# A graph layer on one core: smaller chunks of the sorted edge rows, three a step instead of two, in a loop body of twelve steps instead of six

## The chip, the core and the metric

The kernel runs on one core of one Trainium2 chip. The metric is the device time of one execution in microseconds; each kernel's time is the median of several executions. The engines are named as in the profile: PE (TensorE; PEld is its weight loads), DVE (VectorE), ACT (ScalarE), POOL (GpSimd) and SP (SyncE, which here only starts DMAs). A letter q behind an engine's name (DVEq, SPq) marks what its sequencer does itself: register arithmetic, semaphore waits, branches, loads of registers.

## What is computed

One message-passing layer over 12,500 atoms and 212,500 edges, then a residual and a layer norm. Cut to what matters:

```
h    = x @ W_in                                      # 12500 x 128
Wij  = ssp(edge_attr @ W_f1 + b_f1) @ W_f2 + b_f2    # 212500 x 128, ssp = softplus - log 2
x_ij = h[dst] * Wij * edge_weight                    # gathered by dst, which is sorted
agg  = segment_sum(x_ij, src, 12500)                 # added up by src, which is not sorted
out  = ssp(agg @ W_o1 + b_o1) @ W_o2 + b_o2
y    = layernorm(x + out)
```

All of it is float32; `h` is kept as three bfloat16 parts.

## The kernel before

**Edges.** The edges are worked on in 416 groups of 512 (`GROUP`), four tiles of 128 each, numbered by `group(i, c)`. For each group PE, ACT and DVE make the 512 messages (`filter_in`, `pick_rows`, `filter_out` on PE; abs, exp, ln and the edge weight on ACT; `pick_step`, `ssp_step`, `msg_step` on DVE). The messages must be added up by `src`, so they are sorted first: DVE finds for each edge its place (`rank_step`, four times a group, and `slot_step`), and POOL writes each tile of 128 messages to these places in a DRAM table `slots` (`scatter`, four indirect DMAs a group, line 485). `slots` holds the rows ordered by block of 128 atoms.

**Regions and chunks.** The groups are split into three regions (`REGION_ENDS`), each with its own part of `slots`. Once all groups of a region have landed, its rows are read back in chunks of 512 places: a chunk is one DMA of SP into a buffer `chunk` (`load_chunk`, line 407; `value_load` at line 399 reads the chunk's first row from a table `first_i` into a register of SP). Every block of atoms begins a new chunk, so a region of g groups has g + 100 chunks, 716 in all. For a chunk DVE makes a one-hot matrix of 128 x 512 (`hot_step`, line 1040), PE multiplies the chunk by it, tile by tile (`add_chunk`, line 666), into one of two PSUM banks, and DVE adds the 128 x 128 result to a column block of `agg_t` (`sum_step`, line 1071). The column is in a register that `read_cols` (line 1056) fills from the table `sum_col`.

**Order of the work.** Nothing is scheduled by a tool. Each engine runs a function `edge_step(i, c)` over the steps c, in the order in which its lines stand. A step works on one group, as long as there are groups, and from step 169 on (one past `FIRST`, the end of the first region) also on two chunks. Edge steps end at 415; the chunks go on to step 526. So there are four stages: groups alone (steps 0 to 168), groups with chunks (169 to 415), chunks alone (416 to 479), and chunks with output batches (`OUT_FROM`, step 480 on), in which every second step also takes one of 25 batches of 512 atoms through the last two products and the layer norm (`out_first`, `out_second`, `out_ssp`, `residual`, `rstd_step`). Engines meet through semaphores: a DVE sum waits for PE's product of the chunk (`chunk_mm`), PE's product waits for the one-hot (`hot_done`) and for the sum two chunks back (`sum_done`), and SP waits before it overwrites a chunk buffer.

**Loops.** `over_edges` writes the steps of a stage as a loop `Fori` whose body holds `UNROLL` = 6 steps, and writes out without a loop the steps between the stages (where a region ends, or an engine's lead would cross it). Inside the loop over groups with chunks, `read_cols` reads the twelve columns of an iteration at once, near its start; in the steps outside loops it reads two a step. All steps from 480 on are outside loops.

## Time and profile before

| | us |
|---|---|
| median of 3 runs | 2763.39 (2760.87 to 2764.34) |
| the profiled execution | 2757.57 |
| its span, first to last instruction | 2755.7 |
| DVE busy in the span | 2342.4 (85%) |
| PE busy | 2113.9 (77%) |
| POOL busy | 1705.3 (62%) |
| ACT busy | 1445.9 (52%) |

The profile is of one execution. Busy shares are means over all four stages, whose limits differ, so they are read stage by stage. A row of the timeline gives the start, the duration and the instruction, and in brackets the idle time of that engine just before it with what ended it. Durations of neighbours on DVE overlap a little: what one instruction costs in a row of others is the distance from its start to the next one's.

### The profile page before, as it was taken

To read this page: it belongs to the slowest core of one execution; us is meant where nothing else is said; L and a number is where in the kernel's file an instruction comes from. 1 tells how busy PE (TensorE), PEld (TensorE's weight loads), DVE (VectorE), ACT (ScalarE), POOL (GpSimd) and SP (SyncE) were. 2 spreads that over 40 slices of the span, in tenths; PEclk is the share of its full clock that TensorE was granted. 3 is DMA by queue.
4 is the path that set the end of the run, shared out by engine and by line. 5 is a ranking of instruction groups with operands and counts; after the bars stand their busy time and mean duration, and the time that the engine had idled before them with its cause. 6 is when DMAs were issued, how large, how long until landed. Compare 5 with 4: busy or idle time off the path is not lost.

```text
span 2755.7 us, 73574 instructions
## 1 busy us (share of the span) xinstructions
PE 2113.9 (77%) x16068; PEld 1716.7 (62%) x16068; DVE 2342.4 (85%) x8639; ACT 1445.9 (52%) x3604; POOL 1705.3 (62%) x1720
## 2 busy tenths in 40 slices
PE   4666677666666768888888888888888888777886
PEld 4544455444444557777777777777777777666775
DVE  6687777777777779999999999999999999766886
ACT  1556666666666655555555555555555555000454
POOL 4177777777777767777777777777777777200000
PEclk9788888988888889999999999999999999999998
DMA  4623333332333356666666666666766666677664
GB/s 150 215 86 99 98 96 94 98 98 92 97 98 97 94 149 187 187 190 187 188 188 189 187 188 193 194 187 186 190 188 187 187 189 177 173 191 196 194 199 133
DMA packets 237858, 435.20 MB, mean 158 GB/s; under 512 B 48844, under 2 KB 76436, under 8 KB 237668
## 3 DMA queue, kind: packets, MB, share of 16 engines
q1 hardware_dynamic: 179776, 309.51, 43.0%
q0 software_dynamic: 56256, 120.64, 12.1%
q10 hardware_dynamic: 1739, 4.09, 0.4%
q8 instruction: 31, 0.51, 0.1%
q14 instruction: 56, 0.45, 0.1%
HBM read 303.95 MB, written 130.09 MB: 158 GB/s over the span
## 4 chain that ended last, share of the span: by engine, by line
DVE 34%; issue 28%; POOL 16%; PE 8%; DMA 7%; DVEq 5%; ACT 1%; SPq 0%; POOLq 0%; ACTq 0%
POOL slots L485 16%; DVE rank_all L1019 8%; DVE arena L996 6%; DVE next_slot L1022 5%; DVE agg_t L1071 4%; PE ps L666 3%; DMA arena<-slots 3%; DVE arena L1040 3%; DMA slots<-arena,row_idx 3%; DVE arena L1008 2%; DVE row_idx L1031 1%; PE ps L694 1%; DVE pick_bits L987 1%; DVEq L1040 1%; DVEq L1056 1%
## 5 line engine op out<-in xcount | busy, mean ns | idle before, releaser
L485 POOL DMA_INDIRECT slots<-arena,row_idx x1664 | 1661.9, 999 | 640.6 <-issue 511.2
L666 PE MATMUL ps<-arena 128*128 128x128 f32 x5728 | 779.6, 282 | 274.1 <-DVE agg_t L1071 274.1
L666 PEld LDWEIGHTS ps<-arena 128*128 128x128 f32 x5728 | 689.0, 192 | 343.7 <-DVE arena L1040 264.8
L797 ACT ACTIVATE arena<-ps,cut_sb 128x128 f32<-128x128 f32 x1664 | 475.6, 368 | 407.7 <-PE ps L641 403.3
L1019 DVE SCALAR_TENSOR_TENSOR rank_all<-ramp_sb,hi_f,next_slot 128x104 f32<-128x104 f32 x1664 | 536.8, 323 | 64.0 <-DVE row_idx L1031 30.3
L1040 DVE SCALAR_TENSOR_TENSOR arena<-arena,block_low,ramp_sb 128x512 f32<-128x512 f32 x716 | 535.6, 748 | 57.4 <-DMA arena<-slots 50.0
L1022 DVE SCALAR_TENSOR_TENSOR next_slot<-ramp_sb,hi_f,next_slot 128x104 f32<-128x104 f32 x1664 | 540.1, 325 | 0.2
L653 PEld LDWEIGHTS ps<-w_f_sb,arena 128*128 128x128 f32 x3328 | 475.3, 206 | 53.7 <-issue 14.7
L653 PE MATMUL ps<-w_f_sb,arena 128*128 128x128 f32 x3328 | 475.6, 290 | 0.0
L618 PE MATMUL ps<-rbf_in,w_f_sb 128*128 128x512 f32 x832 | 467.0, 645 | 6.9 <-DMA rbf_in<-rbf_t 6.9
L651 PE MATMUL ps<-bias,ones 128*128 128x512 bf16 x416 | 168.4, 405 | 288.7 <-DVE arena L996 288.7
L651 PEld LDWEIGHTS ps<-bias,ones 128*128 128x128 bf16 x416 | 40.8, 98 | 546.2 <-DVE arena L996 474.0
L641 PE MATMUL ps<-h_win,pick_bits 128*128 128x128 bf16 x4992 | 380.1, 231 | 0.0
L641 PEld LDWEIGHTS ps<-h_win,pick_bits 128*128 128x128 bf16 x4992 | 346.0, 105 | 8.8 <-DMA h_win<-h_parts 1.4
L771 ACT ACTIVATE arena<-ps 128x512 f32<-128x512 f32 x416 | 251.4, 604 | 164.7 <-PE ps L618 164.7
L996 DVE SCALAR_TENSOR_TENSOR arena<-ps,arena 128x512 f32<-128x512 f32 x416 | 286.7, 689 | 43.9 <-ACT arena L787 42.9
L787 ACT ACTIVATE arena<-arena,half_sb 128x512 f32<-128x512 f32 x416 | 300.2, 722 | 13.5
L1008 DVE TENSOR_TENSOR arena<-ps,arena 128x512 f32<-128x512 f32 x416 | 284.8, 685 | 10.6 <-PE ps L653 10.1
L779 ACT ACTIVATE arena<-arena 128x512 f32<-128x512 f32 x416 | 262.3, 630 | 13.3
L808 ACT COPY arena<-src_f 128x4 f32 (+1 forms) x416 | 78.4, 188 | 328.7 <-DMA slots<-arena,row_idx 328.4
L528 POOL DMA_DIRECT2D out<-rbf_in x25 | 13.6, 545 | 372.6 <-ACT rbf_in L845 372.6
L1071 DVE TENSOR_TENSOR agg_t<-agg_t,ps 128x128 f32 x716 | 202.7, 283 | 45.0 <-DVE agg_t L1071 22.9
(109 smaller groups left out, 1121.0 us busy)
## 6 DMA issues: line engine op xcount, KB each, us to landing
arena<-slots SPq DMA_DIRECT2D x716, 264.0 KB
dst_rep_bits<-dst SPq DMA_DIRECT2D x208, 256.0 KB
slots<-arena,row_idx POOLq DMA_INDIRECT x1664
h_win<-h_parts SPq DMA_DIRECT2D x208, 96.0 KB
rbf_in<-rbf_t SPq DMA_DIRECT2D x208, 84.0 KB
h_parts<-agg_t SPq DMA_DIRECT2D x25, 384.0 KB, 3.4
x_in<-x_cols SPq DMA_DIRECT2D x25, 256.0 KB, 4.0
x_in<-x_rows SPq DMA_DIRECT2D x25, 256.0 KB, 3.7
```

Of the source, the lines that this page charges most:

```text
L485: nc.gpsimd.indirect_dma_start(out=slots, out_offset=bass.IndirectOffsetOnAxis(ap=row_idx[:, c % RING, q:q + 1].bitcast(u32), axis=0), in_ ...
L618: nc.tensor.matmul(ps_z[:, c % 2, :], w_f1_sb[:, :], rbf_in[:, section_slot(c), half * GROUP:(half + 1) * GROUP], start=True, stop=True).t ...
L641: last = nc.tensor.matmul(ps_h[:, c % 2, q * FEAT:(q + 1) * FEAT], lhs, rhs, start=(t == 0), stop=(t == PARTS - 1))
L653: last = nc.tensor.matmul(ps_w[:, c % 2, q * FEAT:(q + 1) * FEAT], act1[:, c % 2, q * P:(q + 1) * P], w_f2_sb[:, :], start=False, stop=(q ...
L666: last = nc.tensor.matmul(ps_c[:, turn(c, r, 2), 0:P], chunk[:, turn(c, r, CHUNK_BUFS), t, 0:FEAT], one_hot[:, turn(c, r, ONE_HOTS), t, :] ...
L797: last = nc.scalar.activation(h_cut[:, c % 2, q, :], ps_h[:, c % 2, q * FEAT:(q + 1) * FEAT], ACT.Copy, scale=cut_sb[:, ds(group(i, c) * T ...
L996: nc.vector.scalar_tensor_tensor(out=act1[:, c % 2, :], in0=ps_z[:, c % 2, :], scalar=0.0, in1=yz[:, c % 2, :], op0=ALU.max, op1=ALU.add). ...
L1008: nc.vector.tensor_tensor(ring[:, c % RING, :, 0:FEAT], ps_w[:, c % 2, :].rearrange("p (q f) -> p q f", q=4), h_cut[:, c % 2, :, :], ALU.m ...
L1019: nc.vector.scalar_tensor_tensor(out=rank_all[:, :], in0=ramp_sb[:, 0:BLOCKS], scalar=hi_f[:, ds(tile, 1)], in1=next_slot[:, region(i, c), ...
L1022: nc.vector.scalar_tensor_tensor(out=next_slot[:, region(i, c), :], in0=ramp_sb[:, 0:BLOCKS], scalar=hi_f[:, ds(tile, 1)], in1=next_slot[: ...
L1040: nc.vector.scalar_tensor_tensor(out=one_hot[:, turn(c, r, ONE_HOTS), :, :], in0=chunk[:, slot, :, FEAT].unsqueeze(2).to_broadcast([P, TIL ...
L1071: nc.vector.tensor_tensor(agg_t[:, ds(col, P)], agg_t[:, ds(col, P)], ps_c[:, turn(c, r, 2), 0:P], ALU.add).then_inc(sum_done, 1)
```

## The change

A chunk has 256 places (`CHUNK_SLOTS`) instead of 512, in two tiles instead of four. A region of g groups has 2g + 100 chunks, 1132 in all. Three chunks belong to a step (`CHUNKS_PER_GROUP`), with 18 chunk buffers instead of 6 and 9 one-hot buffers instead of 4. The regions are 158, 134 and 124 groups long instead of 168, 132 and 116, so chunks begin at step 159 and end in step 536, and outputs begin at step 506 and come three in four steps. `UNROLL` is 12. SP reads the first rows of up to twelve chunks by one load (`read_firsts`), DVE the columns of up to twelve in several loads an iteration (`read_cols`, now called twice a step). The tables of chunks are made region by region in more steps of the first stage. In the last stage `act1` is written in another order, so that PE's `out_second` reads contiguous columns, and the batch's parts on each engine stand one or two steps closer.

```diff
-UNROLL = 6
+UNROLL = 12
-REGION_ENDS = (168, 300, GROUPS)
+REGION_ENDS = (158, 292, GROUPS)
+CHUNK_TILES = 2
+CHUNK_SLOTS = CHUNK_TILES * P
-REGION_CHUNKS = [g + OUT_BLOCKS for g in REGION_GROUPS]
+REGION_CHUNKS = [g * (GROUP // CHUNK_SLOTS) + OUT_BLOCKS for g in REGION_GROUPS]
-CHUNKS_PER_GROUP = 2
-CHUNK_BUFS, ONE_HOTS = 6, 4
+CHUNKS_PER_GROUP = 3
+CHUNK_BUFS, ONE_HOTS = 18, 9
...
+            def read_firsts(i, c):
+                steps = 1 if isinstance(i, int) else {0: 2, 2: 4, 6: 4, 10: 2}.get(c + 3, 0)
+                ks = [(c + j, r) for j in range(steps) for r in range(CHUNKS_PER_GROUP)]
...
-                first = sp.value_load(first_i[0:1, ds(k, 1)], min_val=0, max_val=(GROUPS + REGIONS - 1) * GROUP)
...
-                             slots[ds(first, GROUP), :].rearrange("(p t) f -> p (t f)", t=TILES_PER_GROUP)).then_inc(
+                             slots[ds(first, CHUNK_SLOTS), :].rearrange("(p t) f -> p (t f)", t=CHUNK_TILES)).then_inc(
...
-                for t in range(TILES_PER_GROUP):
+                for t in range(CHUNK_TILES):
...
-                                            act1[:, slot, :].rearrange("f (p k) -> f k p", k=4)[:, k, :], w_o2_sb[:, :],
+                                            act1[:, slot, k * P:(k + 1) * P], w_o2_sb[:, :],
...
-                    in0=chunk[:, slot, :, FEAT].unsqueeze(2).to_broadcast([P, TILES_PER_GROUP, P]),
+                    in0=chunk[:, slot, :, FEAT].unsqueeze(2).to_broadcast([P, CHUNK_TILES, P]),
...
+                if isinstance(i, int):
+                    start, n = (c - 1, 1), 3 if first else 0
+                else:
+                    start, n = (c - first, 0), {0: 12 * first, 11: 0 if first else 1}.get(c, 12 if c % 4 == 3 and not first else 0)
...
             def edge_step(i, c):
                 rank_step(i, c + 1, 0)
+                read_cols(i, c, 1)
+                sum_step(i, c - 1, 1)
                 hot_step(i, c + 1, 0)
-                read_cols(i, c - 1)
-                sum_step(i, c - 1, 0)
                 rank_step(i, c + 1, 1)
-                sum_step(i, c - 1, 1)
+                sum_step(i, c - 1, 2)
                 pick_step(i, c + 2)
+                read_cols(i, c, 0)
                 msg_step(i, c)
+                sum_step(i, c, 0)
                 rank_step(i, c + 1, 2)
                 hot_step(i, c + 1, 1)
                 ssp_step(i, c + 1)
                 rank_step(i, c + 1, 3)
+                hot_step(i, c + 1, 2)
                 slot_step(i, c + 1)
                 table_step(i, c)
-                residual(0, out_batch(i, c, 4))
-                rstd_step(0, out_batch(i, c, 6))
+                residual(0, out_batch(i, c, 3))
+                rstd_step(0, out_batch(i, c, 5))
                 out_ssp(0, out_batch(i, c, 1))
```

What DVE's program holds in the middle of a step of the loop with groups and chunks, before (`rank_all` and `next_slot` are the two halves of `rank_step`, `arena<-arena,block_low,ramp_sb` is the one-hot, `agg_t` the sum, `pick_bits` is `pick_step`; ISA and REGISTER_ALU rows are the sequencer's):

```order
L1040 ISA
L1040 SCALAR_TENSOR_TENSOR arena<-arena,block_low,ramp_sb 128x512
L1071 ISA
L1071 TENSOR_TENSOR agg_t<-agg_t,ps 128x128
L1016 REGISTER_ALU
L1019 ISA
L1019 SCALAR_TENSOR_TENSOR rank_all,slot_f<-ramp_sb,hi_f,next_slot 128x104
L1022 SCALAR_TENSOR_TENSOR next_slot<-ramp_sb,hi_f,next_slot 128x104
L1071 ISA
L1071 TENSOR_TENSOR agg_t<-agg_t,ps 128x128
L987 ISA
L987 TENSOR_SCALAR pick_bits<-dst_rep_bits,base_lane 128x512
```

The same place after the change, in a step that holds a load of twelve columns (lines 1027 and 1030 are 1019 and 1022 of before, 1081 is 1071, 995 is 987, 1016 is `msg_step`):

```order
L1024 REGISTER_ALU
L1027 ISA
L1027 SCALAR_TENSOR_TENSOR rank_all,slot_f<-ramp_sb,hi_f,next_slot 128x104
L1030 SCALAR_TENSOR_TENSOR next_slot<-ramp_sb,hi_f,next_slot 128x104
L1081 ISA
L1081 TENSOR_TENSOR agg_t<-agg_t,ps 128x128
L995 TENSOR_SCALAR pick_bits<-dst_rep_bits,base_lane 128x512
L1066 REGISTER_ALU
L1066 TENSOR_LOAD sum_col
L1016 TENSOR_TENSOR arena<-ps,arena 128x4x128
L1081 ISA
L1081 TENSOR_TENSOR agg_t<-agg_t,ps 128x128
```

A third sum has come in behind the message product, and in this step a register load stands ahead of that product. Two of twelve steps have such a load of twelve here, one has a load of one, and the first step of the body has one of twelve behind its first `next_slot`; before, there was one load of twelve in six steps, behind a one-hot. This loop's body counts 194 instructions on DVE in such a listing before and 433 after (PE 184 and 347, SP 112 and 181, ACT 90 and 176, POOL 33 and 63); the listing leaves out waits that are instructions of their own.

SP's program in the loop of chunks alone, before (two chunks; each has its own register load):

```order
L399 ISA
L399 TENSOR_LOAD first_i
L399 ISA x2
L407 ISA
L407 DMA arena<-slots 128x528
L399 ISA
L399 TENSOR_LOAD first_i
L399 ISA x2
L407 ISA
L407 DMA arena<-slots 128x528
```

And after (the first three chunks of the six or twelve that one load serves; line 422 is 407 of before):

```order
L405 TENSOR_LOAD first_i
L420 REGISTER_ALU
L422 ISA
L422 DMA arena<-slots 128x264
L420 REGISTER_ALU
L422 ISA
L422 DMA arena<-slots 128x264
L420 REGISTER_ALU
L422 ISA
L422 DMA arena<-slots 128x264
```

The load and its two register steps have gone from between the DMAs, and each DMA brings half as much.

## Rows read from the trace of the kernel before

**Rows 1.** Busy time by engine in four stages; behind PEclk the DMA share and GB/s:

```profile
300.00:900.00 600.00, 401.87 (x2697) 285.95 (x2695) 451.32 (x1879) 371.19 (x942) 457.34 (x469) 0.87 0.32 96
1100.00:2300.00 1200.00, 1029.77 (x8512) 859.94 (x8510) 1160.49 (x4368) 697.07 (x1746) 880.85 (x873) 1.00 0.68 188
2400.00:2500.00 100.00, 71.55 (x568) 65.72 (x567) 68.89 (x141) 0.00 (x0) 0.00 (x0) 1.00 0.71 190
2570.00:2720.00 150.00, 127.08 (x817) 111.84 (x817) 129.26 (x421) 72.63 (x170) 9.99 (x19) 1.00 0.69 199
```

**Rows 2.** Groups by line from 300 to 900 us, POOL's scatter:

```profile
L485 POOL DMA_INDIRECT slots<-arena,row_idx x469 | 457.6, 976 | 143.0 <-issue 128.0 <-DVE arena L1008 13.7 <-ACT arena L808 1.2
```

**Rows 3.** Message products by stage: duration min/median/max, first and last start:

```profile
L1008 DVE TENSOR_TENSOR arena<-ps,arena x168: 671/684/693, 123.0 to 981.8; 128x512 f32<-128x512 f32 x168
...
L1008 DVE TENSOR_TENSOR arena<-ps,arena x246: 671/686/695, 1009.5 to 2354.5; 128x512 f32<-128x512 f32 x123
```

**Rows 4.** Timeline of DVE inside the loop with groups and chunks:

```profile
1541.49 0.75 DVE L1040 SCALAR_TENSOR_TENSOR arena<-arena,block_low,ramp_sb 128x512 f32<-128x512 f32 x1
1542.15 0.28 DVE L1071 TENSOR_TENSOR agg_t<-agg_t,ps 128x128 f32 x1
1542.35 0.32 DVE L1019 SCALAR_TENSOR_TENSOR rank_all<-ramp_sb,hi_f,next_slot 128x104 f32<-128x104 f32 x1
...
1542.59 0.32 DVE L1022 SCALAR_TENSOR_TENSOR next_slot<-ramp_sb,hi_f,next_slot 128x104 f32<-128x104 f32 x1
1542.83 0.28 DVE L1071 TENSOR_TENSOR agg_t<-agg_t,ps 128x128 f32 x1
1543.03 0.35 DVE L987 TENSOR_SCALAR pick_bits<-dst_rep_bits,base_lane 128x512 bf16<-128x512 int16 x1
```

**Rows 5.** Timeline of DVE just behind the loop's branch:

```profile
1524.49 0.33 DVE L1019 SCALAR_TENSOR_TENSOR rank_all<-ramp_sb,hi_f,next_slot 128x104 f32<-128x104 f32 x1 [0.51 <-DVE row_idx L1031]
...
1526.09 0.29 DVE L1071 TENSOR_TENSOR agg_t<-agg_t,ps 128x128 f32 x1 [0.37 <-issue]
```

**Rows 6.** DVE's column loads: twelve columns in the loop, two outside loops:

```profile
L1056 DVEq TENSOR_LOAD <-sum_col x16: 846/852/970, 1128.1 to 1624.3; - x16
...
L1056 DVEq TENSOR_LOAD <-sum_col x37: 522/527/534, 2577.2 to 2723.2; - x37
```

**Rows 7.** Chunks alone: one-hots from 2365 to 2545 us, DVE's waits in 100 us:

```profile
L1040 DVE SCALAR_TENSOR_TENSOR arena<-arena,block_low,ramp_sb x126: 746/752/755, 2365.9 to 2544.5; 128x512 f32<-128x512 f32 x126
...
DVE arena L1040 <- DMA arena<-slots: 18.7, 29, 0.9
DVE agg_t L1071 <- DVE agg_t L1071: 7.2, 35, 0.2
```

**Rows 8.** SP's register load for one chunk, 2444.4 to 2445.75 us:

```profile
L399 SPq FUSED_REGOPS  x3: 51/51/152, 2444.4 to 2445.7; - x3
...
L399 SPq SEQ_ASSERT  x1: 18/18/18, 2445.0 to 2445.0; - x1
```

**Rows 9.** Output stage: residuals by start, and one in DVE's timeline:

```profile
L1157 DVE TENSOR_TENSOR arena<-ps,x_in x19: 692/692/692, 2574.1 to 2720.4; 128x512 f32<-128x512 f32 x19
...
2615.09 0.69 DVE L1157 TENSOR_TENSOR arena<-ps,x_in 128x512 f32<-128x512 f32 x1 [0.42 <-PE ps L694]
```

**Rows 10.** Branches, and DVE waits that are instructions of their own:

```profile
L712 PEldq COMPARE_BRANCH  x1: 3476/3476/3476, 2738.0 to 2738.0; - x1
...
L321 DVEq COMPARE_BRANCH  x72: 50/56/69, 247.3 to 2541.9; - x72
...
L1068 DVEq EVENT_SEMAPHORE  x715: 21/21/21, 1008.4 to 2732.3; - x179
```

**Rows 11.** All DMA queues with traffic from 1070 to 1688 us:

```profile
q1 hardware_dynamic: 50078, 85.81, 55.2%
q0 software_dynamic: 14366, 30.37, 13.1%
```

**Rows 12.** A queue with traffic besides those, from 1688 to 1790 us:

```profile
q14 instruction: 11, 0.09, 0.3%
```

More of the change, by code:

```diff
@@ L118, in gnn_program @@
         ones_f = sb("ones_f", [P, P], f32)
-        ARENA = 13488
+        ARENA = 13760
         arena = sb("arena", [P, ARENA], f32)
@@ L312, in over_edges @@
                     if r == 0:
-                        first = 3
+                        first = 2
                 else:
```

155 lines of the change are left out of this document (75 added, 80 removed).

## The prediction

> **What bounds the kernel now.** I read the table of stages first, since the mean over the span mixes four of them. With groups alone (300 to 900 us) DVE is busy 75% and PE 67%; with groups and chunks (1100 to 2300) DVE is busy 97%; with chunks alone 69%; with the outputs 86% [rows 1]. So each stage has a pace of its own, and I look for it in the groups by line, the timeline and the waits.
>
> Groups alone: 168 message products in 858.8 us between the first and the last start, 167 steps of 5.14 us [rows 3]. POOL has 469 scatters in 600 us, 1.28 us each, four a group: 5.12 us, with hardly a wait for DVE (13.7 us of 600) [rows 2]. POOL is the pace here.
>
> Groups with chunks: 246 products in 1345.0 us, 5.490 us a step [rows 3]. DVE's timeline has no gap inside a step: one-hot to sum 0.66 us, sum to rank 0.20, one half of a rank to the next instruction 0.24, sum to pick 0.20 [rows 4]. Gaps stand only at the loop's edge: 0.51 us behind the branch and 0.37 behind the load of twelve columns [rows 5], once in six steps. DVE is the pace.
>
> Chunks alone: 126 one-hots from 2365.9 to 2544.5, so 178.6/62.5 = 2.86 us a step of two. DVE waits 18.7 us in 100 for chunks to land [rows 7]. One chunk takes SP 1.3 us from one register load to the next (2444.4 to 2445.7), of which the load and its checks are about 0.6 (up to the assert at 2445.0) [rows 8]; twice that is 2.6 of the 2.86. SP, not DVE, is most of the pace.
>
> Outputs: 19 residuals from 2574.1 to 2720.4, 8.13 us a batch of two steps and four chunks; DVE waits only 0.42 us in one, for PE's product at line 694 [rows 9].
>
> **The change, part by part.**
>
> *Half-size chunks on DVE.* The trace has no one-hot of 256. The pitch of a DVE instruction is a fixed part and a part by length: a rank half of 104 elements takes 0.24 us, the one-hot of 512 takes 0.66 [rows 4], so 408 elements cost 0.42 and 256 elements should cost 0.24 + 152 x 0.42/408 = 0.40. Its bounds are 0.33 (half of 0.66) and 0.66 (nothing saved); I take 0.40, since both known rows are a 32-bit three-operand instruction with a scalar by pointer. The sum keeps its 0.20. A step pays 3 x (0.40 + 0.20) = 1.80 instead of 2 x (0.66 + 0.20) = 1.72: 0.06 to 0.08 more, and takes in 768 places instead of 1024. All told DVE's chunk work goes from 716 x 0.86 = 616 us to 1132 x 0.60 = 679.
>
> *Column loads.* A load of twelve holds DVE's sequencer 0.85 us, of two 0.53 [rows 6]. In the old loop one such load stands behind a one-hot, which covers all but 0.37 us of it. In the new body one stands behind a `next_slot` (0.24 long), so some 0.8 shows; two stand behind `pick_step`, where the sequencer is ahead by perhaps half a microsecond, so 0.4 each; the load of one shows 0.1. That is 1.7 us in twelve steps instead of 0.75. Bounds: nothing (all covered) and 3 x 1.0. Against it stands one branch gap of 0.51 fewer. Net per twelve steps: 0.06 x 12 + 0.95 - 0.51 = 1.1 to 1.2, 0.09 a step: 5.58.
>
> *Fewer groups alone, more with chunks.* The first stage loses 10 steps of 5.14: -51.4. The passage between the stages (981.8 to 1009.5) I leave as it is: its stall waits for the last scatter to land. Then 255 steps of 5.58 = 1422.9 instead of 1345.0: +77.9. Together +26.5.
>
> *The loop body of twelve steps.* A taken branch costs DVE 0.056 us in 72 loops' edges, but PE's branch at 2738.0, whose target lies far ahead in code that had not run, took 3.48 us [rows 10]. And the queue that brings instructions is silent while the loops run: from 1070 to 1688 only two data queues have traffic [rows 11], while the written-out steps from 1688 to 1790 bring eleven packets on it [rows 12]. So an engine keeps a loop's body once it has it, and pays 3.4 us where a branch's target is not kept. The longest body that DVE keeps is 194 listed instructions plus the waits that are instructions of their own (one for nearly each sum [rows 10]), 240 by my estimate; the new body is 433 plus about 120. Whether 550 are kept, no row can show. Bounds for each taken branch: 0 and 3.4 us. I take the upper one: a body 2.3 times as long as any that DVE is seen to keep is more likely past the end of the store than not, and the first page of it is then gone when the branch comes. Nothing can cover it, as DVE has no slack in this stage. There are 17, since the two loops run 10 and 9 iterations: 17 x (3.4 - 0.05) = +57. In the first stage DVE has a quarter of its time free, in the third the body is short (165 listed): nothing there.
>
> The Trainium skill ("Runtime: NRT & Kernel Launch", section on instruction fetch mechanics) says that an engine holds 512 instructions, TensorE 2048, and that a taken branch to a page not held waits for its DMA. By it DVE's new body misses at every edge, PE's does not, and the sum is the one with the 57 us; no run so far shows the limit.
>
> *Chunks alone.* SP: one chunk costs 1.3 - 0.6 = 0.7, three 2.1, and a share of four loads in twelve steps, about 0.2: 2.3 a step. DVE: two sums with 0.22 behind them, one sum waiting for the sum before (0.20 + 0.29 of its own duration = 0.49; such waits are the 7.2 us in 35 cases [rows 7]), three one-hots of 0.40: 2.13; the loads and the branch show about 3.1 us in twelve steps, 0.26. DVE is the pace with 2.39, SP just behind. The first chunk of the last region must wait for the last scatter as now, and its one-hot stands in DVE's step 418 now (2365.9 [rows 7]) and 419 then. From there it is 62 steps of 2.86 to the first output step now, 177.3 us, and 87 of 2.39 then, 207.9: +30.5. Bounds for the step are 2.1 (loads covered) and 2.9 (as now).
>
> *Outputs.* A batch still has four chunks: 4 x (0.66 - 0.40) = 1.04 less on DVE; PE's contiguous `act1` should remove the 0.42; fewer steps per batch save about 0.15 of waiting between sums, and the loads, now at the head of a step, cost 0.2 more. 8.13 becomes 6.7, over the 24 intervals of 25 batches: 24 x 1.4 = -34.
>
> **The sum**, against the profiled execution of 2757.6 (span 2755.7): +26.5 + 57 + 30.5 - 34 = +80, 2837.6. The median of the runs, 2763.4, is 5.8 above that execution, so 2843.
>
> **Rivals.**
>
> *The body is kept.* Then no branch costs more than now, and +23 remains: 2786 by the median. For it: PE already keeps a body of 184 listed rows, of which most are matmuls with a weight load each. Against: the store has an end, and the DVE body more than doubles. The page named above speaks against it.
>
> *The small one-hot costs half.* This is the one that ends faster. It needs the body kept and the 256-wide one-hot at half of 0.66, 0.33 instead of 0.40: 0.07 x 1132 = 79 us less, 2707. It ends faster than before from +23 - 28.5 on, a price of 0.40 - 28.5/1132 = 0.375 or less. Against it is the rank's 0.24 us at 104 elements [rows 4], which by the half rule would be 0.13.
>
> *A DMA row costs by its number, not its size.* A chunk's 128 rows are half as long. Chunks alone show a DMA share of 0.71 at 2.86 us a step [rows 1], 2.03 us of DMA work for two chunks. By bytes three small ones are 1.5 us, under DVE's 2.39; by number 3.05, and that is the pace: 87 x 0.66 = 57 us more, 2900. With groups the share of 0.68 of 5.49 us would grow by 1.0 us and still stay under the step. No row separates the two prices; the stage is slower only where the price comes to more than 2.39 us for three chunks, over half of the way from 1.5 to 3.05.
>
> **Chances and range.** 0.66 for the forecast, 0.22 for the kept body, 0.06 for the half-price one-hot or another gain of its size, 0.06 for the DMA rows. The forecast's own spread is the branch (3.0 to 4.2 us each: 17 x 0.6 = 10), the loads (10) and the two late stages (15): 2815 to 2868. The range goes down over the kept body, whose own spread is 2765 to 2803, and a little above: 2772 to 2870. A change within 0.2% (5.5 us) is what a measurement of this kernel cannot tell from none. Faster 0.07, same 0.04 (the low edge of the kept body), slower 0.89.
>
> **What the profile after would show.** One-hots of 256 at a pitch of 0.40. Steps with groups and chunks of 5.58 without the edges. At each end of the loop's body on DVE a branch of over 3 us, and packets of the instruction queue all through 1000 to 2300 us; if that queue is silent there, the 57 us are wrong. DVE waiting hardly at all for chunks after the last group. Residuals 6.7 us apart. The forecast fails if the body is kept, or if DVE's loads are covered where I let them show.

## The result: 2.8% slower, and the profile after

| | before | after |
|---|---|---|
| median, us | 2763.39 | 2839.81 |
| fastest and slowest | 2760.87 to 2764.34 | 2836.31 to 2848.93 |
| profiled execution: time, span | 2757.6, 2755.7 | 2836.3, 2834.5 |

The ratio is 1.028, with a 95% interval of 1.026 to 1.031. The forecast was 2843 in a range of 2772 to 2870. The total is right to 3 us. None of its four terms is: they miss by 8 to 21 us each, and the misses cancel. The rows of after by stage, to be laid beside [rows 1] (busy time of PE, PEld, DVE, ACT and POOL; then the granted clock, the DMA share and GB/s):

```profile
300.00:900.00 600.00, 404.13 (x2704) 292.11 (x2702) 448.82 (x1881) 370.99 (x942) 456.99 (x470) 0.85 0.33 97
1100.00:2300.00 1200.00, 967.21 (x7299) 754.59 (x7297) 1132.12 (x4588) 665.86 (x1672) 870.93 (x837) 0.97 0.55 158
2430.00:2600.00 170.00, 135.38 (x819) 110.52 (x820) 131.70 (x411) 0.00 (x0) 0.00 (x0) 0.97 0.63 170
2650.00:2800.00 150.00, 105.17 (x536) 80.61 (x536) 116.16 (x435) 70.73 (x164) 9.28 (x17) 0.86 0.41 123
```

With groups and chunks, DVE was busy 1160 of 1200 us and is now busy 1132, at a stage that got slower: it idles where it had no slack. The message products give the paces (duration min/median/max, first and last start; beside [rows 3]):

```profile
L1016 DVE TENSOR_TENSOR arena<-ps,arena x158: 671/683/692, 120.9 to 920.5; 128x512 f32<-128x512 f32 x158
```
```profile
L1016 DVE TENSOR_TENSOR arena<-ps,arena x255: 671/672/693, 953.3 to 2407.2; 128x512 f32<-128x512 f32 x128
```

The span's +78.8 us splits at three points: the last message product (2354.5, now 2407.2) gives +52.7 for all steps with groups; from there to the first output product on PE (2546.3, now 2637.7) it is 191.8 against 230.5, +38.7; the rest is 209.4 against 196.8, -12.6.

**Where DVE idles with groups and chunks.** DVE's timeline at one edge of the loop's body (start, duration, then in brackets the idle time before it and its releaser; "issue" means that nothing visible was waited for):

```profile
1193.16 0.47 DVE L1048 SCALAR_TENSOR_TENSOR arena<-arena,block_low,ramp_sb 128x256 f32<-128x256 f32 x1
1193.56 0.15 DVE L1039 CAST row_idx<-slot_f 128x4 int32<-128x4 f32 x1
1196.58 0.33 DVE L1027 SCALAR_TENSOR_TENSOR rank_all<-ramp_sb,hi_f,next_slot 128x104 f32<-128x104 f32 x1 [2.87 <-issue]
...
1197.95 0.29 DVE L1081 TENSOR_TENSOR agg_t<-agg_t,ps 128x128 f32 x1 [0.79 <-issue]
1198.28 0.48 DVE L1048 SCALAR_TENSOR_TENSOR arena<-arena,block_low,ramp_sb 128x256 f32<-128x256 f32 x1
1198.68 0.32 DVE L1027 SCALAR_TENSOR_TENSOR rank_all<-ramp_sb,hi_f,next_slot 128x104 f32<-128x104 f32 x1
```

The gap is 2.87 us where [rows 5] have 0.51, once in twelve steps. From 1000 to 2410 us there are 17 such gaps, of 2.69 to 3.86 us (total, times, longest):

```profile
DVE rank_all L1027 <- issue: 54.5, 17, 3.9
```

The last two rows of the timeline also show the small one-hot's pitch, 0.40 us. The branch itself is short; the time passes behind it (all nine such branches between 1100 and 1680 us, of the rows of the loop's line):

```profile
L324 DVEq COMPARE_BRANCH  x9: 60/63/68, 1124.2 to 1677.0; - x9
```

And the queue that was silent in [rows 11] now works in the same stretch (packets, MB, share):

```profile
q1 hardware_dynamic: 63721, 67.93, 41.3%
q0 software_dynamic: 13826, 29.22, 13.2%
q14 instruction: 103, 0.84, 0.5%
```

The stage with groups alone shows the same thing where it costs nothing. DVE's waits from 300 to 880 us are below. The 20 in the second row are two at each of ten edges, one of 3.2 to 4.6 us right behind the branch and a short one soon after. POOL's pace hides them, as the waits for its scatters shrink.

```profile
DVE row_idx L1039 <- DMA slots<-arena,row_idx: 58.5, 59, 2.1
DVE rank_all L1027 <- issue: 40.2, 20, 4.6
DVE arena L1004 <- ACT arena L795: 26.5, 61, 0.6
```

**Where it idles later.** DVE's waits with the chunks alone (2430 to 2630 us) and in the outputs (2640 to 2800 us):

```profile
DVE agg_t L1081 <- PE ps L673: 34.5, 78, 0.9
DVE agg_t L1081 <- issue: 6.8, 6, 1.2
DVE arena L1048 <- DMA arena<-slots: 2.1, 4, 1.0
```
```profile
DVE agg_t L1081 <- PE ps L673: 22.0, 28, 1.8
DVE agg_t L1081 <- issue: 7.6, 16, 0.7
```

The waits for chunk DMAs of [rows 7] are nearly gone; in their place DVE waits for PE's third product of each step. One such step, from DVE's timeline:

```profile
2523.61 0.29 DVE L1081 TENSOR_TENSOR agg_t<-agg_t,ps 128x128 f32 x1 [0.38 <-PE ps L673]
2523.83 0.88 DVE L1048 SCALAR_TENSOR_TENSOR arena<-arena,block_low,ramp_sb 128x256 f32<-128x256 f32 x2
2524.63 0.28 DVE L1081 TENSOR_TENSOR agg_t<-agg_t,ps 128x128 f32 x1
2524.82 0.48 DVE L1048 SCALAR_TENSOR_TENSOR arena<-arena,block_low,ramp_sb 128x256 f32<-128x256 f32 x1
2525.22 0.28 DVE L1081 TENSOR_TENSOR agg_t<-agg_t,ps 128x128 f32 x1
2525.88 0.29 DVE L1081 TENSOR_TENSOR agg_t<-agg_t,ps 128x128 f32 x1 [0.38 <-PE ps L673]
```

PE may only begin the third product of a step when the first sum has left its buffer, since there are two buffers; DVE then waits 0.38 us for it, in every step of 2.27 us where nothing else stands.

In the outputs PE also runs slower than before: the granted clock is 0.86, where [rows 1] have 1.00. PE's products of chunks, from 2650 to 2800 us, and from 2570 to 2720 us in the kernel before (busy us, mean ns, idle before):

```profile
L673 PE MATMUL ps<-arena 128*128 128x128 f32 x308 | 57.3, 336 | 45.7 <-DVE agg_t L1081 45.0
L666 PE MATMUL ps<-arena 128*128 128x128 f32 x592 | 73.5, 277 | 24.1 <-DVE agg_t L1071 24.1
```

PE is busy less there and idle more, and each product takes longer. In the trace the granted clock falls from 2.4 to 1.2 GHz for 3.4 us at a time, for one at 2697.4 us, when PE had stood idle for 3 us.

### The profile page after: what moved, and what is told of

Same layout as the page of the kernel before. It is cut to its first block, busy times and chain, and to the rows that moved or that the text cites. A ratio compares the mean times of both kernels' runs of the same rounds, so it can differ in the third digit from the quotient of the medians.

```text
span 2834.5 us, 73452 instructions
## 1 busy us (share of the span) xinstructions
PE 2115.8 (75%) x14852; PEld 1626.1 (57%) x14852; DVE 2407.8 (85%) x9472; ACT 1444.5 (51%) x3604; POOL 1734.4 (61%) x1720
## 4 chain that ended last, share of the span: by engine, by line
DVE 32%; issue 32%; POOL 14%; PE 8%; DVEq 7%; DMA 4%; ACT 1%; SPq 1%; POOLq 0%; ACTq 0%
POOL slots L503 14%; DVE rank_all L1027 8%; DVE next_slot L1030 6%; DVE agg_t L1081 6%; PE ps L673 5%; DVE arena L1048 4%; DMA slots<-arena,row_idx 3%; DVEq L1048 2%; DVE arena L1016 2%; DVE arena L1004 2%; DVEq L1081 1%; DVE row_idx L1039 1%; DVEq L1066 1%; DVE pick_bits L995 1%; DVE stats L1166 1%
## 5 line engine op out<-in xcount | busy, mean ns | idle before, releaser
L503 POOL DMA_INDIRECT slots<-arena,row_idx x1664 | 1690.8, 1016 | 666.1 <-issue 500.9
L673 PEld LDWEIGHTS ps<-arena 128*128 128x128 f32 x4528 | 621.9, 200 | 499.7 <-issue 342.4
L1027 DVE SCALAR_TENSOR_TENSOR rank_all<-ramp_sb,hi_f,next_slot 128x104 f32<-128x104 f32 x1664 | 531.0, 319 | 117.1 <-issue 94.7
L1048 DVE SCALAR_TENSOR_TENSOR arena<-arena,block_low,ramp_sb 128x256 f32<-128x256 f32 x1132 | 529.4, 476 | 16.4 <-DMA arena<-slots 14.2
L1030 DVE SCALAR_TENSOR_TENSOR next_slot<-ramp_sb,hi_f,next_slot 128x104 f32<-128x104 f32 x1664 | 532.2, 320 | 1.1
L660 PEld LDWEIGHTS ps<-w_f_sb,arena 128*128 128x128 f32 x3328 | 473.0, 205 | 27.9 <-issue 15.1
L625 PE MATMUL ps<-rbf_in,w_f_sb 128*128 128x512 f32 x832 | 474.0, 653 | 7.1 <-DMA rbf_in<-rbf_t 7.1
L1081 DVE TENSOR_TENSOR agg_t<-agg_t,ps 128x128 f32 x1132 | 314.5, 278 | 100.0 <-PE ps L673 62.7
L648 PE MATMUL ps<-h_win,pick_bits 128*128 128x128 bf16 x4992 | 394.3, 236 | 0.0
L648 PEld LDWEIGHTS ps<-h_win,pick_bits 128*128 128x128 bf16 x4992 | 359.5, 107 | 9.5 <-DMA h_win<-h_parts 1.1
```

What stands on the lines that cost most here:

```text
L503: nc.gpsimd.indirect_dma_start(out=slots, out_offset=bass.IndirectOffsetOnAxis(ap=row_idx[:, c % RING, q:q + 1].bitcast(u32), axis=0), in_ ...
L625: nc.tensor.matmul(ps_z[:, c % 2, :], w_f1_sb[:, :], rbf_in[:, section_slot(c), half * GROUP:(half + 1) * GROUP], start=True, stop=True).t ...
L648: last = nc.tensor.matmul(ps_h[:, c % 2, q * FEAT:(q + 1) * FEAT], lhs, rhs, start=(t == 0), stop=(t == PARTS - 1))
L660: last = nc.tensor.matmul(ps_w[:, c % 2, q * FEAT:(q + 1) * FEAT], act1[:, c % 2, q * P:(q + 1) * P], w_f2_sb[:, :], start=False, stop=(q ...
L673: last = nc.tensor.matmul(ps_c[:, turn(c, r, 2), 0:P], chunk[:, turn(c, r, CHUNK_BUFS), t, 0:FEAT], one_hot[:, turn(c, r, ONE_HOTS), t, :] ...
L1027: nc.vector.scalar_tensor_tensor(out=rank_all[:, :], in0=ramp_sb[:, 0:BLOCKS], scalar=hi_f[:, ds(tile, 1)], in1=next_slot[:, region(i, c), ...
```

## The experiments

Twelve kernels ran. Times are medians; a ratio is to the kernel before in the same batch of runs (whose median was 2757 to 2762 us), with its 95% interval.

### A body of six steps in the changed kernel

```
-UNROLL = 12
+UNROLL = 6
-    start, n = (c - first, 0), {0: 12 * first, 11: 0 if first else 1}.get(c, 12 if c % 4 == 3 and not first else 0)
+    start, n = (c - first, 0), {0: 12 * first, 3: 0 if first else 7}.get(c, 0)
```

(SP's reads and the loops' first iteration are set to match.)

> The changed kernel with loop bodies of six steps in place of twelve (about 280 VectorE instructions a body in place of about 550), the column registers read by 18 and by 21 a body. My theory: the 2.87 us in front of the one-hot at the head of each body comes from a body that is too long to be kept in the instruction store, against 0.51 us for the kept bodies of the kernel before. The store's limit lies, by the two kernels' groups-alone stages, between about 240 kept instructions (no stall) and about 320 (a stall a turn). If 280 are kept, the 17 stalls of 2.36 us extra go (-40), 18 more edges of 0.51 come (+9) and 18 more register loads of about 0.8 (+14): about 2823 us, with hardly any instruction packets from 300 to 2300 us. If 280 are not kept, twice as many stalls: 35 x 2.36 + 14 - 40 = about +57, 2897 us. Rival, the stall belongs to every taken branch behind many register loads and not to the length: 2.87 us in front of each of 35 bodies too, but with few instruction packets.

(The reads are in fact of twelve and of seven values a body.) Measured: 2903.87 us, 1.0516 (1.0497 to 1.0535): 6 us over the second case of the expectation (2897), but not for its reason. There are 56 instruction packets in the whole run, as before the change, and none between 1070 and 1688 us, so the body of about 280 instructions is kept and the long gap behind the branch is gone. But another took its place. DVE's timeline at the head of one body:

```profile
1171.25 0.33 DVE L1027 SCALAR_TENSOR_TENSOR rank_all<-ramp_sb,hi_f,next_slot 128x104 f32<-128x104 f32 x1
...
1174.70 0.29 DVE L1081 TENSOR_TENSOR agg_t<-agg_t,ps 128x128 f32 x1 [2.88 <-issue]
```

Behind `next_slot` stands the read of twelve registers. Its durations in two bodies that follow each other (three of 14 reads from 1060 to 1300 us; the middle one is a read of seven; columns as for the branch):

```profile
L1066 DVEq TENSOR_LOAD <-sum_col x3: 860/1666/2937, 1171.5 to 1208.0; - x3
```

The twelve values took 2.94 us at 1171.5 and 0.86 at 1208.0, and so on in turn: bodies of 34.0 and 36.7 us alternate. The stage with the chunks alone has 15.3 and 18.8 us in turn, 34.1 for twelve steps where the changed kernel has 29.6. The run said nothing yet on the gain from a kept body, so it was repeated with other reads (below).

### A body of twelve steps in the kernel before

```
-UNROLL = 6
+UNROLL = 12
-                    steps = UNROLL if c == -1 else 0
+                    steps = 6 if c in (-1, 5) else 0
```

(The loops' first iteration is set to match.)

> The kernel before with loop bodies of twelve steps in place of six (about 475 VectorE instructions a body in place of about 240), everything else as it was, the column registers read as often as before. My theory (a long body is fetched again at each turn): 17 edges of 2.87 us in place of 35 of 0.51, +31 us: 2794 us, with instruction packets all through from 1000 to 2300 us and VectorE idle for about 3 us ahead of one instruction in each 66 us. Rival (the length of the body is free, the stall of the changed kernel has to do with its larger register loads or with its three chunks): half the edges go, -9 us: 2754 us, no instruction packets.

Measured: 2806.29 us, 1.0162 (1.0143 to 1.0180). The long body alone makes the kernel before slower by 44 us, 13 more than expected. Its gaps are longer than in the changed kernel: 15 in the stage with chunks, 57.8 us together. DVE's timeline behind one branch, and the queues from 1140 to 1688 us:

```profile
1205.86 0.33 DVE L1019 SCALAR_TENSOR_TENSOR rank_all<-ramp_sb,hi_f,next_slot 128x104 f32<-128x104 f32 x1 [3.89 <-issue]
```
```profile
q14 instruction: 46, 0.38, 0.2%
```

The rival, that length is free, is out. And the loops can be compared at equal length. Here twelve steps with two chunks of 512 take (1618.1 - 1131.9)/7 = 69.5 us, in the changed kernel twelve steps with three chunks of 256 take (1677.0 - 1124.2)/8 = 69.1; two bodies of six in the kernel before take 66.1. The gaps differ, though: in these stretches they are 3.86 us in the mean here and 2.88 in the changed kernel, and the kernel before has two of 0.51. Without them twelve steps take 65.6, 66.2 and 65.1 us. Of the 3.0 us by which twelve steps got slower, 1.9 are the gap, 0.5 stand beside the gap in a long body with the old chunks too, and 0.6, or 0.05 us a step, are left for the new chunks. The branches' rows:

```profile
L321 DVEq COMPARE_BRANCH  x8: 68/68/69, 1131.9 to 1618.1; - x8
```
```profile
L321 DVEq COMPARE_BRANCH  x17: 56/56/56, 1127.0 to 1656.2; - x17
```

(The first is the kernel before with the long body, the second the kernel before.)

### A hint ahead of the branch

```
-                with engine.Fori(first, last) as i:
+                with nc.Fori(first, last, engines=[engine.engine], hint_back_edge=engine is nc.vector) as i:
```

Measured: 2805.00 us, 1.0158 (1.0139 to 1.0176), 35 us under the changed kernel. The steps from the first with chunks to the last message product take 1429.2 us in place of 1469.7, -40.5. Packets still come, the gap does not (queue from 1070 to 1688 us; DVE's timeline behind the branch):

```profile
q14 instruction: 98, 0.80, 0.5%
```
```profile
1195.80 0.33 DVE L1027 SCALAR_TENSOR_TENSOR rank_all<-ramp_sb,hi_f,next_slot 128x104 f32<-128x104 f32 x1 [0.45 <-DVE row_idx L1039]
...
1197.23 0.29 DVE L1081 TENSOR_TENSOR agg_t<-agg_t,ps 128x128 f32 x1 [0.86 <-issue]
```

So the gap is the time of a fetch that begins when the branch is taken, and it can be begun earlier. The 17 gaps of 54.5 us have become (DVE's waits from 1000 to 2410 us):

```profile
DVE rank_all L1027 <- DVE row_idx L1039: 7.8, 17, 0.5
```

That is 46.7 us less of gaps for 40.5 us less of time. `pick_step` takes 503 ns in the mean here (1100 to 2300 us) against 475 in the changed kernel, about 7 us over the stage, which would make up the difference. So the branch term of the sum is 40.5 us net, 46 by the gaps alone. The read of twelve registers behind the branch stays; DVE's wait for it is 0.86 us.

With groups alone the hint does more. From 300 to 880 us no instruction packet comes, where the changed kernel has 48, and the gap is 0.57 us. The stage is no shorter for it (803.9 us from the first to the last message product, against 799.6), as POOL is its pace.

### The outputs' activation in the old order

```
-                                            act1[:, slot, k * P:(k + 1) * P], w_o2_sb[:, :],
+                                            act1[:, slot, :].rearrange("f (p k) -> f k p", k=4)[:, k, :], w_o2_sb[:, :],
```

(and `out_ssp` writes it densely, as in the kernel before)

> The changed kernel, with the output stage's activation act1 written in the order of the kernel before: VectorE's out_ssp should take 0.68 us in place of 1.03, TensorE's product of the second output layer 1.93 us in place of 1.05. If VectorE sets the pace of the output stage (my theory: about 8 us a batch, of which VectorE waits about 1.4 us for TensorE), the stage gets shorter by up to 20 x 0.35 = 7 us: 2833 us. Rival, TensorE's 0.88 us more a batch stands on the path: up to +17 us, 2857 us. Within 3 us of 2840 if the two cancel.

Measured: 2854.36 us, 1.0343 (1.0325 to 1.0362): 14.6 us slower by the medians, of which 10.5 stand behind the first output product (207.3 us in place of 196.8). `out_ssp` falls from 1.03 to 0.69 us as it should, and it does not help: what PE takes longer costs more. DVE's sums wait 31.3 us for PE in 160, where the changed kernel had 22.0, and PE's product at line 701 takes 385 ns in place of 276 (DVE's groups, then PE's; count, busy us, mean ns, idle before):

```profile
L1081 DVE TENSOR_TENSOR agg_t<-agg_t,ps 128x128 f32 x80 | 22.8, 285 | 42.2 <-PE ps L673 31.3 <-issue 10.9
...
L1149 DVE SCALAR_TENSOR_TENSOR arena<-ps,arena 128x512 f32<-128x512 f32 x20 | 13.8, 689 | 0.3 <-issue 0.3
```
```profile
L701 PE MATMUL ps<-w_o_sb,arena 128*128 128x128 f32 x160 | 38.4, 385 | 0.0
```

### The same edit alone on the kernel before

```
-                                            act1[:, slot, :].rearrange("f (p k) -> f k p", k=4)[:, k, :], w_o2_sb[:, :],
+                                            act1[:, slot, k * P:(k + 1) * P], w_o2_sb[:, :],
```

(and `out_ssp` writes it strided, as in the changed kernel)

> The kernel before with another part of the change alone: the output stage's act1 is written in the order in which TensorE then reads it densely, so that out_ssp takes 1.03 us on VectorE in place of 0.68 and the product of the second layer 1.05 on TensorE in place of 1.93. The reverse edit on the changed kernel cost 14.6 us. If TensorE stands on the path of the outputs in the kernel before too: about -12 us, 2750 us. If VectorE bounds them there: 20 x 0.35 = +7 us, 2769 us.

Measured: 2756.62 us, 0.9996 (0.9985 to 1.0007). Nothing: neither 12 us gained nor 7 lost. The order of `act1` is worth 10 to 15 us only in the changed kernel, so the gain is not the edit's own. I read it as one of an arrangement in which DVE waits for PE.

### SP's reads in one go, alone on the kernel before

```
+                steps = 1 if isinstance(i, int) else {0: 2, 2: 4}.get(c + 3, 0)
...
-                first = sp.value_load(first_i[0:1, ds(k, 1)], min_val=0, max_val=(GROUPS + REGIONS - 1) * GROUP)
+                k, slot, first = chunk_of(i, c, r), turn(c, r, CHUNK_BUFS), firsts[c, r]
```

> The kernel before, with one part of the change alone: SyncE reads the first rows of four and of eight chunks in one go, inside loops, in place of one read ahead of each chunk's load. Everything else as it was. In the stage with the chunks alone VectorE is busy 110 of 160 us and waits 29.5 us for chunk DMAs, of which SyncE issues one per 1.3 us, 0.6 of it the read and what hangs on it. If SyncE sets that stage's pace, its 62 steps of 2.86 us fall to about 2.45: -25 us, 2738 us, and the waits for DMAs there nearly go. Rival: TensorE and the two sum buffers set the pace just behind it: -5 us, 2758 us, the waits turn into waits for TensorE. The groups' stages should not change.

Measured: 2755.35 us, 0.9991 (0.9979 to 1.0002): nothing on the whole. From the last message product to the first output product it is 187.6 us against 191.8, where -25 was expected, and DVE's waits for chunks from 2380 to 2540 us stand almost as they were (29.5 us before):

```profile
DVE arena L1054 <- DMA arena<-slots: 28.2, 44, 0.9
```

SP does not gain from its time. It now waits for PE's products to free a chunk buffer, from 2390 to 2500 us in the kernel before and here:

```profile
SPq L406 <- PE ps L666: 10.9, 25, 0.9
SPq L419 <- PE ps L680: 53.1, 80, 1.5
```

The reading in the prediction, that SP is most of the pace of the stage with the chunks alone, is wrong as a statement of what bounds that stage by itself.

### Four sum buffers in the changed kernel

From the end of the groups on two PSUM banks lie idle. They are taken in as buffers for the chunks' products:

```
+        def late(i, c):
+            return group(i, c) >= GROUPS + 3 if isinstance(i, int) else loop_region[0] >= REGIONS
+        def sum_buffer(i, c, r):
+            t = turn(c, r, 4)
+            return ps[:, (6, 7, 0, 1)[t] if late(i, c) else 6 + t % 2, 0:P]
...
-                    pe.wait_ge(sum_done, k - 1)
+                    pe.wait_ge(sum_done, sums_before(i, c, r))
```

(`sums_before` is k - 1 as before, and k - 3 once the four are in use.)

> The changed kernel, with four buffers in place of two for the chunks' products on TensorE from the end of the groups on (two idle banks are taken in). In the stage with the chunks alone every step of three chunks shows one wait of VectorE of 0.38 us for the third product, since TensorE may only begin it when the first sum has left its buffer; 34.7 us of such waits in 200 us. My theory: with three chunks a step and two buffers this handshake holds the stage and part of the outputs: about -30 us in the 87 steps and up to -10 in the outputs, 2805 us. Rival: SyncE's chunk loads (about 0.7 us each, 2.1 us a step) or TensorE's own work are next, 2.27 us of step against 1.95 of VectorE's work: -10 us, 2830 us, with waits for DMAs in place of those for TensorE.

Measured: 2816.84 us, 1.0217 (1.0193 to 1.0241), against 1.0283 for the changed kernel. Where the gain falls is not where it was expected: -11.2 us from the last message product to the first output product (219.3 against 230.5), where -30 was expected, and -13.7 in the outputs (183.1 against 196.8). With the chunks alone the loop's twelve steps take 27.9 us in place of 29.6. In the outputs residuals now start 7.35 us apart (15 intervals), 7.95 before, and DVE's waits for PE fall from 22.0 in 160 us to this in 135:

```profile
DVE agg_t L1092 <- PE ps L684: 7.6, 11, 2.0
DVE agg_t L1092 <- issue: 5.1, 9, 0.7
```

### A body of six steps again, reads of six registers

```
-UNROLL = 12
+UNROLL = 6
-    start, n = (c - first, 0), {0: 12 * first, 11: 0 if first else 1}.get(c, 12 if c % 4 == 3 and not first else 0)
+    start, n = (c - first, 0), ({0: 6} if first else {1: 6, 3: 6, 5: 1}).get(c, 0)
```

(SP's reads and the loops' first iteration are set to match.)

> The changed kernel with loop bodies of six steps again (about 280 VectorE instructions), but with registers read six at a time on VectorE and SyncE. In the first kernel with bodies of six the branch's stall was gone and no more instruction packets came than before the change, yet every second body had a read of twelve registers that took 2.94 us where the other took 0.86 (the bodies' reads lie 72 bytes apart there, 144 or 48 in the others), and SyncE's reads of twelve took 1.4 and 2.9 in turn. If these reads were all that ate the gain: 17 stalls of 2.36 us less, 18 edges of 0.51 more, 35 heads with a read of 0.9 in place of 17 with 0.8: -40 + 9 + 18, 2827 us, and the chunks alone as in the changed kernel. If a body of 280 is itself slower: over 2860 us. If reads of six are slow in turn as well: 2850 to 2900 us.

Measured: 2862.42 us, 1.0377 (1.0352 to 1.0402), the third of the three cases. There are 56 instruction packets again, and none of the long gaps behind branches. But the read at each body's head shows twice as often, now at 0.8 or some 1.5 us in turn (six values each time), so two bodies take 69.2 us, as much as the changed kernel's one of twelve. What 17 gaps of 2.36 us gave is paid back in edges and reads. The other 20 us are lost with the chunks alone, 33.0 us for twelve steps against 29.6. The two kernels with six-step bodies show that a body of about 280 is kept. That a kept body would be faster with cheap reads is not shown: in both, the dear reads came with it.

### Both helpful edits on the changed kernel

(The hint and the four sum buffers, as above.)

> The changed kernel with both edits that helped it: the hint on VectorE's loop branches (alone 1.0158 of the kernel before) and four sum buffers from the end of the groups on (alone 1.0217, where the changed kernel stands at 1.0283). They act in different stages, edges against chunks alone and outputs, so their gains should add: 1.0283 - 0.0125 - 0.0066 = 1.009 of the kernel before, about 2785 us. What is left over the kernel before would then be the longer stage with the chunks alone. If the two share a cause, 1.012 or more.

Measured: 2777.48 us, 1.0064 (1.0049 to 1.0079). They add up, stage by stage: -40.4 us from the first message product with chunks to the last, -11.0 from there to the first output product, -11.4 in the outputs. Of the changed kernel's 2.8%, 2.2 points are these two.

### Nine chunk buffers in place of eighteen

```
-CHUNK_BUFS, ONE_HOTS = 18, 9
+CHUNK_BUFS, ONE_HOTS = 9, 9
```

(and the slice of the arena that holds them cut to nine)

> The changed kernel with 9 chunk buffers in place of 18, 1.2 MB of loads under way at most in place of 2.4 (the kernel before: 1.6 MB in six). It tests what the waits for chunk DMAs in the kernel before (28 of 160 us with the chunks alone, not moved by SyncE's reads in one go) come from, and whether the 18 buffers earn anything in the changed one. If the number of buffers under way holds such waits off, they come back here: 10 to 30 us more with the chunks alone, 2850 to 2870 us. If the three 256-row chunks a step are themselves light enough for the DMA engines (62 per cent busy), nothing changes: 2840 us, 1.028 of the kernel before.

Measured: 2833.31 us, 1.0269 (1.0255 to 1.0283), the same as the changed kernel. The second half of the buffers earns nothing: 1.2 MB under way are enough there, which speaks against too few bytes under way (1.6 MB) as the cause of the waits for chunks in the kernel before. More buffers in that kernel were not tried.

### The parts on the kernel before

The reads in one go, the new order of `act1`, four sum buffers and the hint, all on the kernel before, with its chunks of 512 and its body of six.

> The kernel before with everything that was good for the changed one: reads of first rows in one go (alone 0.9991), act1 in the other order (alone 0.9996), four sum buffers from the end of the groups on, and the hint on VectorE's loop branches. Its loop bodies of 240 instructions are kept, so the hint has only the 0.51 us at an edge to work on; with two chunks of 512 a step it has hardly a wait for a sum buffer. My theory: nothing adds up, 0.996 to 1.000 of the kernel before. If the hint shortens the kept edges too, or the outputs gain from the buffers, down to 0.99, and it beats both kernels.

Measured: 2710.39 us, 0.9826 (0.9812 to 0.9839): faster than both kernels, and against my theory. The steps in the loops with groups take as long as before (33.1 us for six), so the hint does nothing on a kept body. From the last message product to the first output product it is 149.4 us in place of 191.8, and 200.7 in place of 209.4 from there on. Busy times from 2390 to 2500 us, in this kernel and in the kernel before:

```profile
2390.00:2500.00 110.00, 106.25 (x816) 96.40 (x816) 95.00 (x205) 0.00 (x0) 0.00 (x0) 1.00 0.84 250
```
```profile
2390.00:2500.00 110.00, 78.33 (x620) 71.83 (x619) 75.74 (x156) 0.00 (x0) 0.00 (x0) 1.00 0.72 190
```

PE is now busy 97% and the DMA engines move 250 GB/s in place of 190.

### Four sum buffers alone on the kernel before

> The kernel before with four sum buffers from the end of the groups on, and nothing else. All four parts together were 0.9826 of it, -42 us in the stage with the chunks alone (a step of 2.15 us in place of 2.86) and -9 us in the outputs, where the reads in one go and act1's order had each given nothing alone. If the sum buffers alone are what held that stage (TensorE waited 0.7 to 0.9 us a step for a sum, and the loads wait for TensorE's product to free a chunk buffer): 0.983 to 0.987, about 2712 to 2725 us. If SyncE's reads stand right behind them (1.3 us a chunk, 2.6 a step): half the gain in that stage, -17 us, and the outputs' share, 0.991, about 2735 us.

Measured: 2729.23 us, 0.9891 (0.9874 to 0.9907), nearest to the second case. The same stretch, busy times and DVE's first wait:

```profile
2390.00:2500.00 110.00, 95.13 (x690) 82.55 (x689) 82.69 (x173) 0.00 (x0) 0.00 (x0) 1.00 0.76 212
```
```profile
DVE arena L1051 <- DMA arena<-slots: 13.8, 29, 1.5
```

It takes 172.7 us from the last message product to the first output product, -19.1, where all parts gave -42.4, and the outputs 195.7, -13.7. The reads in one go are the likely other part: they were worth nothing alone and are the only one of the remaining parts that touches the chunks' loads. SP's waits for a free chunk buffer bear this out. With the four sum buffers alone SP has none from 2390 to 2500 us, so it is held by its own program alone; with all parts it waits again, and PE is busy 97%:

```profile
SPq L430 <- PE ps L691: 34.4, 75, 0.8
```

The pair without the other two edits was not run. The wait for DMAs in the kernel before was the end of a ring: a load waits for PE to free a chunk buffer, PE waits for the sum to free a sum buffer, and DVE's next one-hot waits for the load. With SP quick and PE held, or PE free and SP slow, the ring turns at nearly the old pace or half way; with both it goes at PE's own.

In the outputs the other parts cost something: 200.7 us with all of them, 195.7 with the buffers alone. `out_ssp` takes 1.05 us in the first and 0.68 in the second, 25 times, and with all parts DVE is busy 137 of 150 us (2530 to 2680 us), with no wait for PE, so the order of `act1` is the likely reason; it was not run with the buffers alone.

## Why the prediction came out as it did, step by step

- **Half-size chunks on DVE: right.** The pitch is 0.40 us, as worked out, three times a step, and in the stage with groups the new chunks cost 0.05 us a step, near the 0.06 to 0.08 I said.
- **Column loads: too large, hidden by a cost that I had not listed.** I let 1.7 us show in twelve steps; 0.8 shows, the read at the body's head, and the two behind `pick_step` are covered. But `pick_step` itself takes 0.2 us longer in most steps: its rows from 1100 to 2300 us, after and before.

```profile
L995 DVE TENSOR_SCALAR pick_bits<-dst_rep_bits,base_lane x208: 334/555/572, 1104.8 to 2293.8; 128x512 bf16<-128x512 int16 x104
```
```profile
L987 DVE TENSOR_SCALAR pick_bits<-dst_rep_bits,base_lane x218: 341/350/566, 1102.4 to 2295.5; 128x512 bf16<-128x512 int16 x109
```

  Its mean is 475 ns against 358, 1.4 us in twelve steps, more than the 0.9 that the loads were overpriced by. The hinted kernel, which has no gap behind the branch, takes (1661.6 - 1127.9)/8 = 66.7 us for twelve steps: 5.56 a step, where I said 5.58. The step's size is right; its parts are not. Why `pick_step` is longer beside three chunks a step, and not in the kernel before with the long body, was not tried.
- **Fewer groups alone: -51.4 said, -59.2 measured.** From the first message product to the stage's last it is 799.6 us against 858.8. The ten groups are worth what I said; the other 7.8 are a pace of 5.09 us in place of 5.14, which the runs on both kernels keep (5.09 to 5.13 with the change, 5.14 to 5.19 without). I gave no reason for such a change of pace and have none shown.
- **The loop body of twelve: mechanism right, size too large.** +57 said, +40 measured (the hint's -40.5; the gaps alone are 46 us longer than 17 of 0.51). The body is fetched again at each edge, packets come all through, and the kernel before pays the same way for the same length. The term was mis-sized because I took PE's branch of 3.48 us as the price and took off 0.05; on DVE the gap is 3.2 in the mean, and 0.51 of it was there anyway. I also looked for it in the wrong row: the branch's own record is 0.06 us, and the time stands before the next instruction.
- **I said that the stages around it pay nothing for the fetch**, since the first has slack: right, it pays 40.2 us in 580 there out of time that it would have waited for scatters, and the hint, which takes this away, makes the stage no shorter.
- **Chunks alone: +30.5 said, +38.7 measured, and its reason is wrong.** The new step is 2.47 us by the loop, 2.39 said, which over 87 steps is 7 of the 8 us. The step that failed is "SP, not DVE, is most of the pace" of the stage before: SP's reads in one go alone took 4 us off the stage, and SP then waited 53 of 110 us for PE. Two sum buffers were in the ring with it, and in the new kernel they are what DVE waits for (34.5 us in 200), a wait that my list of DVE's costs does not have.
- **Outputs: -34 said, -12.6 measured.** This is the term that was mis-sized most. Residuals start 7.95 us apart while there are chunks (6.7 said, 8.13 before), and I counted the saving on all 24 intervals, though the last three before have no chunks and are 5.5, 3.8 and 2.9 us. I counted DVE's own savings and no wait for PE. The same two buffers cost 13.7 us here (the run with four), and `out_ssp` became 0.35 us longer, 25 times, 8.8 us, for which I had no entry, though the changed kernel writes its output strided. Together that is 22.5, about the 21.4 missed, but only the first was measured as time of the kernel. How much of the 8.8 lies on the path here is not shown. "PE's contiguous `act1` should remove the 0.42" holds only as far as that the old order costs 10 to 15 us in this arrangement. PE also runs at a granted clock of 0.86 here where it had 1.00 [rows 1], with 336 ns a chunk product for 277. By these rows its 308 products in 150 us take 18 us more; no run separates what of that DVE waits for. It is not what the four buffers removed, as the clock from 2640 to 2775 us is 0.83 with them.
- **The sum.** -17 for the branch, -8 for the pace, -6 in the other steps with groups, +8 and +21 for the two late stages: -2 on the whole. That 2843 lies so near to 2839.8 is luck.
- **The rivals.** The kept body is out (the instruction queue, and the long body in the kernel before). The half-price one-hot is out (0.40 us). DMA rows priced by number are out: with the chunks alone the DMA share is 0.63 of a step of 2.47 us, 1.6 us for three small chunks, near the 1.5 by bytes and far from the 3.05 by number. The rule cited from the Trainium skill ("Runtime: NRT & Kernel Launch", section on instruction fetch mechanics), that a taken branch to a page not held waits for its fetch, is borne out by the 2.87 us. Its figure of 512 instructions is not borne out as a length that is safe. By my count of DVE's rows between two branches in the trace (without those of reading an accumulator, 24 in six steps), loop bodies of about 280 were kept. One of about 319, the groups alone in twelve steps, was fetched again in each of the five kernels that had it without the hint: 48 or 49 packets from 300 to 880 us, and a gap of 2.8 to 4.6 us at each edge. In the two that had it with the hint no packet came there. Why the hint keeps this body, and not the one of 550, no run shows.

## What to carry to other kernels

Before a loop's body is made longer, look at whether the instruction queue is silent inside the loop: as long as it is, an edge is cheap, and past that the same edge costs 3 to 4 us here unless a hint starts the fetch early. Where a stage has a ring (buffer, load, product, sum), a wait names only its last member: here the DMA was named, and more buffers for the sums gave 1.1%, and 1.7% together with the reads in one go, the order of `act1` and the hint, of which the first two alone had given nothing. So the members of a ring are tried together too, not only one by one.

## What the runs showed of the hardware that I had not expected

- A body too long to be kept costs 2.7 to 3.9 us an edge with one body, 3.6 to 4.2 with another (the kernel before, unrolled to twelve). The branch's record shows 0.06 us of it.
- A hint ahead of the branch takes the gap to 0.45 us on a body of 550, while its packets still come (98 for 103). On one of 319 it takes the packets away too (none for 48). On a kept body it changes nothing (33.1 us for six steps with it and without).
- A read of twelve registers takes 0.86 us or 2.94 us, by turns, when the reads of following bodies lie 72 bytes apart, and 0.85 to 1.1 us where they lie 48 or 144 apart; six values take 0.8 to 0.9 or 1.4 to 1.65. Where the values begin in memory seems to decide; that it is the alignment was not tried by itself.
- An edit worth 10 to 15 us in one kernel (the order of `act1`) is worth nothing in the other, and one worth nothing alone (the reads in one go) stands in a group of four that gave 48 us by the ratio, of which the sum buffers alone gave 30.
